# A decoder layer with hand-ordered engines: new orders for three groups of heads, and the first residual from the transposed x

### Which function is being tuned?

```python
# x: 32 sequences of 64 tokens x 512; 32 query heads, 8 kv heads, head size 128
def _L0_attn_ref(hidden_states, q_codes, q_scales, ...):
    q = hidden_states @ _dequant(q_codes, q_scales)      # (codes - 8) * scale per 128 rows
    k = hidden_states @ _dequant(k_codes, k_scales)
    v = hidden_states @ _dequant(v_codes, v_scales)
    ...
    q = _rope(q)
    k = _rope(k)
    ...
    scores = jnp.einsum('bhqd,bhkd->bhqk', q, k) * scale + mask[None, None]
    attn = jax.nn.softmax(scores, axis=-1)
    out = jnp.einsum('bhqk,bhkd->bhqd', attn, v)
    ...
    return out @ _dequant(o_codes, o_scales)
x = _layernorm(x + _L0_attn_ref(x, ...), axis=-1)
x = _layernorm(x + _L0_xattn_ref(ctx_4096, x, ctx_4096), axis=-1)
x = _layernorm(x + _L0_ffn_ref(x, ...), axis=-1)
```

### Which lines change?

The shared order AT, BEGIN and ONCE get new numbers; groups 0, 6 and 7 get tables of their own in OWN. The natural-order copy of x is no longer loaded: x arrives transposed with its tokens by tile, the projections read it by sequence, and the residual is four products a tile with x as the stationary operand. It stands behind group 0's last projection and opens the sum in `acc`.

```diff
 AT = {
-    "project": (0.00, 6.74, 13.04, 23.92, 34.07, 38.83, 40.90, 43.82, 63.53, 67.22, 76.86, 80.92),
-    "scale": (-46.63, -16.16, -8.01, 9.95, 19.64, 23.87),
+    "project": (0.00, 1.23, 4.00, 18.41, 25.64, 27.75, 40.51, 43.41, 50.10, 63.80, 71.54, 76.49),
+    "scale": (-36.98, -27.76, -19.12, 6.25, 10.41, 40.44),
...
-    "center_out": (127.87,),
-    "scale_low": (194.21,),
-    "scale_high": (210.25,),
+    "center_out": (149.65,),
+    "scale_low": (194.64,),
+    "scale_high": (217.08,),
...
-    "exp": (116.23, 118.62),
+    "exp": (125.43, 136.58),
...
-    "load": (152.34,),
+    "load": (34.26,),
 }
-BEGIN = (0.00, 96.30, 195.20, 293.42, 391.70, 489.90, 588.23, 686.58)
-ONCE = {"residual_0": 636.165, "residual_1": 734.445, "mask": 1.56, "context": 793.36, "context_turned": 959.65, "context_low": 858.63, "context_turned_low": 902.04}
+OWN = {
+    0: {
+        "project": (0.00, 10.98, 13.07, 42.02, 43.33, 48.55, 54.79, 58.39, 58.82, 67.83, 76.38, 114.65),
+        "scale": (-11.74, 8.05, 27.23, 41.48, 52.30, 61.69),
...
+        "scores": (161.06,),
...
+        "load": (-25.88,),
+    },
+    6: {
...
+        "center_out": (91.26,),
...
+    },
+    7: {
+        "project": (0.00, 18.23, 18.37, 32.38, 38.91, 47.78, 48.48, 69.23, 87.23, 90.61, 95.74, 102.34),
+        "scale": (-47.71, -24.40, -1.13, 26.49, 71.32, 98.56),
+        "sum": (-10.57, -5.14, 1.51, -0.84, 17.49, 20.09, 43.00, 46.85, 48.97,
+                51.51, 55.72, 57.29, 58.57, 66.75, 70.80, 70.79, 209.77, 214.19),
...
+        "center_out": (205.93,),
+        "scale_low": (245.76,),
+        "scale_high": (246.44,),
...
+        "swap_q": (40.46, 105.13),
...
+        "scores": (155.10,),
+        "top": (177.40,),
+        "exp": (167.10, 170.48),
...
+        "copy_p": (219.05,),
+        "values": (243.97,),
...
+    },
+}
+BEGIN = (0.00, 123.67, 227.87, 332.13, 436.41, 541.30, 638.64, 744.73)
+ONCE = {"residual_0": 122.67, "residual_1": 127.67, "mask": 8.06, "context": 730.66, "context_turned": 968.43, "context_low": 800.41, "context_turned_low": 997.71}
...
-    steps = [(BEGIN[g] + at, name, g, i) for name in names if name in AT for g in range(NKV) for i, at in enumerate(AT[name])]
+    steps = [(BEGIN[g] + at, name, g, i) for name in names if name in AT
+             for g in range(NKV) for i, at in enumerate(OWN.get(g, AT)[name])]
...
+        def by_sequence(columns):
+            return columns.rearrange("p (t a q) -> p a t q", t=TILES, q=SEQ)
...
-                if g == 2:
-                    sp.dma_start(r2[:], x_nat).then_inc(res_in, 16)
                 if g == 3:
-                    sp.wait_ge(k_rotated, g + 1)
+                    sp.wait_ge(residual_added, TILES)
                     sp.dma_start(c32, ctx_nat).then_inc(ctx_in, 16)
...
-                        nc.tensor.matmul(out, lhs, xh[:, c, :], start=True, stop=False)
-                        m = nc.tensor.matmul(out, lhs, xl[:, c, :], start=False, stop=True)
+                        nc.tensor.matmul(out, lhs, by_sequence(xh[:, c, :]), start=True, stop=False)
+                        m = nc.tensor.matmul(out, lhs, by_sequence(xl[:, c, :]), start=False, stop=True)
...
                     pe.wait_ge(consts, 1)
-                    pe.wait_ge(res_in, 16)
-                    nc.tensor.matmul(acc[j][:], ident_unit[:], r2[:, j, :], start=False, stop=False)
+                    pe.wait_ge(xl_ready, 2)
+                    for k in range(KC):
+                        ins = nc.tensor.matmul(acc[j][:, k * P:(k + 1) * P], x32[:, k, j * P:(j + 1) * P], ident_unit[:],
+                                               start=(k == 0), stop=False)
+                    ins.then_inc(residual_added, 1)
...
-                        begin, end = g == 0 and h == 0, g == NKV - 1 and h == REP - 1
-                        nc.tensor.matmul(acc[j][:], oh[:, par, j, h, :], high, start=begin, stop=False)
+                        end = g == NKV - 1 and h == REP - 1
+                        nc.tensor.matmul(acc[j][:], oh[:, par, j, h, :], high, start=False, stop=False)
...
-            "x_t": x[core].reshape(TOK, KC, P).transpose(2, 1, 0),
-            "x_nat": x[core][by_tile].reshape(TILES, P, HID).transpose(1, 0, 2),
+            "x_t": x[core][by_tile].reshape(TOK, KC, P).transpose(2, 1, 0),
```

More of the change, by code:

```diff
@@ L73 @@
 AT = {
-    "project": (0.00, 6.74, 13.04, 23.92, 34.07, 38.83, 40.90, 43.82, 63.53, 67.22, 76.86, 80.92),
-    "scale": (-46.63, -16.16, -8.01, 9.95, 19.64, 23.87),
-    "sum": (-4.52, 1.80, 6.24, 5.91, 9.49, 19.76, 24.58, 31.04, 33.91,
-            34.02, 38.05, 45.44, 45.52, 55.39, 61.47, 62.22, 64.50, 82.30),
-    "center": (-31.80, -3.70, 12.25),
-    "center_out": (127.87,),
-    "scale_low": (194.21,),
-    "scale_high": (210.25,),
-    "cross_k": (86.84,),
-    "cos_k": (70.43,),
-    "swap_k": (85.23,),
@@ L103 @@
-    "load": (152.34,),
-}
-BEGIN = (0.00, 96.30, 195.20, 293.42, 391.70, 489.90, 588.23, 686.58)
-ONCE = {"residual_0": 636.165, "residual_1": 734.445, "mask": 1.56, "context": 793.36, "context_turned": 959.65, "context_low": 858.63, "context_turned_low": 902.04}
+    "project": (0.00, 1.23, 4.00, 18.41, 25.64, 27.75, 40.51, 43.41, 50.10, 63.80, 71.54, 76.49),
+    "scale": (-36.98, -27.76, -19.12, 6.25, 10.41, 40.44),
+    "sum": (-13.02, -8.20, -1.93, -3.32, 1.68, 16.38, 19.42, 22.44, 28.93,
+            36.39, 39.56, 51.78, 43.73, 54.65, 65.68, 72.46, 72.66, 83.49),
@@ new lines @@
+    "center": (-29.78, -15.85, 27.67),
+    "center_out": (149.65,),
+    "scale_low": (194.64,),
+    "scale_high": (217.08,),
+    "cross_k": (79.20,),
+    "cos_k": (88.41,),
+    "swap_k": (84.11,),
+    "finish_k": (111.90,),
+    "cross_q": (10.03, 40.81),
+    "cos_q": (33.53, 94.25),
+    "swap_q": (2.98, 75.07),
+    "finish_q": (29.80, 70.47),
+    "scores": (141.84,),
+    "top": (139.60,),
+    "exp": (125.43, 136.58),
+    "inverse": (165.04,),
+    "normalise": (160.89,),
+    "turn_v": (196.92,),
@@ new lines @@
+    "copy_v": (159.41,),
+    "turn_p": (197.31,),
+    "copy_p": (159.20,),
+    "values": (225.22,),
+    "split_high": (189.17, 193.29),
+    "split_low": (229.15, 265.79),
+    "output": (267.54, 298.81, 320.56, 334.00),
+    "load": (34.26,),
+}
+OWN = {
+    0: {
+        "project": (0.00, 10.98, 13.07, 42.02, 43.33, 48.55, 54.79, 58.39, 58.82, 67.83, 76.38, 114.65),
+        "scale": (-11.74, 8.05, 27.23, 41.48, 52.30, 61.69),
+        "sum": (-46.44, 6.00, 17.97, 22.66, 26.42, 32.30, 32.93, 37.66, 56.73,
+                61.80, 76.86, 78.18, 81.63, 81.71, 86.92, 86.95, 100.70, 105.97),
+        "center": (-48.63, 6.11, 59.77),
+        "center_out": (180.85,),
+        "scale_low": (211.75,),
+        "scale_high": (241.01,),
+        "cross_k": (103.10,),
+        "cos_k": (98.02,),
+        "swap_k": (103.15,),
+        "finish_k": (133.73,),
+        "cross_q": (-2.54, 40.94),
+        "cos_q": (62.95, 111.12),
+        "swap_q": (45.37, 72.60),
+        "finish_q": (22.21, 106.96),
+        "scores": (161.06,),
+        "top": (158.07,),
+        "exp": (141.57, 155.32),
+        "inverse": (193.22,),
+        "normalise": (180.22,),
+        "turn_v": (216.64,),
+        "copy_v": (193.69,),
+        "turn_p": (222.47,),
+        "copy_p": (190.22,),
+        "values": (243.94,),
+        "split_high": (203.70, 217.82),
+        "split_low": (247.94, 281.23),
+        "output": (289.64, 320.32, 335.20, 352.22),
+        "load": (-25.88,),
+    },
+    6: {
+        "project": (0.00, 3.15, 3.45, 21.44, 32.60, 39.65, 51.02, 57.47, 58.11, 77.50, 92.42, 96.75),
+        "scale": (-42.09, -34.42, -0.62, 27.50, 33.65, 50.18),
+        "sum": (-7.18, 3.84, 10.84, -1.98, 6.73, 24.66, 33.55, 35.08, 35.73,
+                48.29, 50.98, 59.66, 61.76, 72.28, 77.50, 73.74, 85.83, 94.88),
+        "center": (-67.61, -16.06, 35.21),
+        "center_out": (91.26,),
+        "scale_low": (209.43,),
+        "scale_high": (233.40,),
+        "cross_k": (84.00,),
+        "cos_k": (84.56,),
+        "swap_k": (57.56,),
+        "finish_k": (95.81,),
+        "cross_q": (19.95, 60.02),
+        "cos_q": (44.02, 89.70),
+        "swap_q": (12.74, 78.06),
+        "finish_q": (40.94, 148.96),
+        "scores": (143.55,),
+        "top": (136.20,),
+        "exp": (156.33, 199.14),
+        "inverse": (168.62,),
+        "normalise": (231.57,),
+        "turn_v": (223.66,),
+        "copy_v": (231.81,),
+        "turn_p": (229.43,),
+        "copy_p": (227.87,),
+        "values": (255.00,),
+        "split_high": (262.64, 264.49),
+        "split_low": (212.55, 284.07),
+        "output": (265.03, 268.40, 293.69, 384.61),
+        "load": (26.54,),
+    },
[4 more added lines that the diff above has]
+                51.51, 55.72, 57.29, 58.57, 66.75, 70.80, 70.79, 209.77, 214.19),
+        "center": (-26.82, 16.39, 19.79),
+        "center_out": (205.93,),
+        "scale_low": (245.76,),
+        "scale_high": (246.44,),
+        "cross_k": (87.07,),
```

(28 more changed lines are left out.)

### What does the profiler show before the change?

How to read it: one execution, slowest core, us unless ns; L and a number is a source line. 1 busy time by engine, 2 the same in 40 slices (tenths; PEclk the granted TensorE clock), 3 DMA queues, 4 the chain that set the end, 5 groups by cost and what they waited for, 6 DMA issues and landing times.

```text
span 213.9 us, 4558 instructions; the slowest of 8 cores (210.3 to 213.9 us)
## 1 busy us (share of the span) xinstructions
PE 183.5 (86%) x1532; PEld 126.1 (59%) x1532; DVE 168.3 (79%) x368; ACT 139.4 (65%) x369; POOL 86.9 (41%) x99
## 2 busy tenths in 40 slices
PE   7178495879999999999999997899699888999970
PEld 2045273665766756766776755444377776787840
DVE  0458989899999999999989997356998986443384
ACT  2516649869879599598688597941699874433420
POOL 8305446255273473462362354327478731000002
PEclk9857998899999999999999999999999999999996
DMA  4999999999999999999992600003999950000002
GB/s 118 165 173 171 167 170 229 150 204 209 179 157 147 181 221 154 209 237 170 167 261 52 193 5 0 3 0 61 147 159 156 191 108 0 3 0 3 0 3 98
DMA packets 8086, 26.84 MB, mean 125 GB/s; under 512 B 1184, under 2 KB 1632, under 8 KB 8064
## 3 DMA queue, kind: packets, MB, share of 16 engines
q0 software_dynamic: 3744, 14.81, 41.5%
q1 hardware_dynamic: 3696, 11.35, 23.8%
q10 hardware_dynamic: 624, 0.39, 1.0%
HBM read 40.77 MB, written 0.59 MB: 193 GB/s over the span
## 4 chain that ended last, share of the span: by engine, by line
PE 72%; DVE 8%; issue 6%; ACT 6%; DMA 4%; POOL 2%; POOLq 0%; DVEq 0%; ACTq 0%
PE ring L859 11%; PE ring L860 10%; PE ps_s L892 6%; PE acc L877 5%; PE acc L879 5%; PE acc L878 5%; DMA w<-in_w_qkv 4%; PE ps_o L921 3%; PE acc L1016 2%; PE acc L989 2%; PE ring L967 2%; ACT prob L522 2%; PE acc L1017 2%; PE ring L1008 2%; PE ring L1007 2%
## 5 line engine op out<-in xcount | busy, mean ns | idle before, releaser
L859 PE MATMUL ring<-xh,w 128*128 128x256 f16 x192 | 48.7, 289 | 14.6 <-issue 8.5
L659 DVE SCALAR_TENSOR_TENSOR part<-ring,sc_qkv,part 128x256 f32<-128x256 f32 x96 | 45.1, 476 | 4.5 <-ACT part L503 3.9
L860 PE MATMUL ring<-xl,w 128*128 128x256 f16 x192 | 48.6, 289 | 0.0
L503 ACT ACTIVATE part<-ring,sc_qkv 128x256 f32<-128x256 f32 x48 | 22.9, 477 | 28.5 <-PE ring L860 28.3
L428 POOL TENSOR_TENSOR q_rot<-q_rot,q_sw 128x512 f32<-128x512 f32 x16 | 20.6, 1286 | 41.8 <-ACT q_sw L531 32.5
L859 PEld LDWEIGHTS ring<-xh,w 128*128 128x128 f16 x192 | 20.2, 105 | 27.0 <-issue 16.4
L350 POOL TENSOR_TENSOR q_js<-q_all,table 128x512 f32<-128x512 f32 x16 | 20.3, 1269 | 24.6 <-DVE q_all L659 23.9
L877 PE MATMUL acc<-wo,oh 128*128 128x512 f16 x64 | 24.3, 379 | 0.1
L879 PE MATMUL acc<-wo,ol 128*128 128x512 f16 x64 | 24.3, 379 | 0.0
L878 PE MATMUL acc<-wo_low,oh 128*128 128x512 f16 x64 | 24.3, 379 | 0.0
L860 PEld LDWEIGHTS ring<-xl,w 128*128 128x128 f16 x192 | 19.8, 103 | 4.3 <-issue 0.7
(11 more groups left out here) (143 smaller groups left out, 461.1 us busy)
## 6 DMA issues: line engine op xcount, KB each, us to landing
s_rows<-s_parts SPq DMA_DIRECT2D x8, 1024.0 KB, 18.7
w<-in_w_qkv POOLq DMA_DIRECT2D x6, 768.0 KB, 15.9
wo<-in_w_out POOLq DMA_DIRECT2D x8, 512.0 KB, 18.6
w<-in_w_ffn POOLq DMA_DIRECT2D x5, 768.0 KB, 18.5
w<-in_w_qkv POOLq DMA_DIRECT2D x6, 256.0 KB, 13.0
x<-in_x_t SPq DMA_DIRECT2D x2, 256.0 KB, 5.9
r<-in_x_nat SPq DMA_DIRECT2D x1, 512.0 KB, 19.0
x<-in_ctx_nat SPq DMA_DIRECT2D x1, 512.0 KB, 13.5
```

What stands on the lines that cost most here:

```text
L503: nc.scalar.activation(part[:, n % 3, 0, :], ring[2 * n % RING][:, 0:TOK], ACT.Copy, scale=sc_qkv[:, g, i, 0:1]).then_inc(act_scaled, 1)
L659: nc.vector.scalar_tensor_tensor(out, ring[(2 * n + c // 2) % RING][:, c % 2 * TOK:(c % 2 + 1) * TOK], sc_qkv[:, g, block_i, c:c + 1], par ...
L859: nc.tensor.matmul(out, lhs, xh[:, c, :], start=True, stop=False)
L860: m = nc.tensor.matmul(out, lhs, xl[:, c, :], start=False, stop=True)
```

### How fast was the old version?

| | before |
|---|---|
| median of 3 runs | 216.61 us (216.4 to 216.86) |
| the profiled execution's own time | 215.74 us |
| its span, slowest core | 213.9 us |
| PE busy | 183.5 us (86%) |
| DVE busy (VectorE) | 168.3 us (79%) |
| ACT busy (ScalarE) | 139.4 us (65%) |
| POOL busy (GpSimd) | 86.9 us (41%) |
| DMA | 26.84 MB, mean 125 GB/s |

### Faster or slower?

New time over old: 0.9949, so faster.

| | before | changed |
|---|---|---|
| median | 216.18 us (20 runs) | 215.26 us (20 runs) |
| ratio to before | | 0.9949, 95% interval 0.9927 to 0.9971 |
| profiled execution's own time | 215.74 us | 213.67 us |
| its span, slowest core | 213.9 us | 211.8 us |
| DMA | 26.84 MB | 26.32 MB |

What follows compares the result with a forecast made beforehand. PE and DVE, both nearly full in the middle groups, and the chain at the attention's ends were taken as bounds; 1.2 + 1.1 + 0.5 = 2.8 us off 216.6 gave 213.8 us, range 211.3 to 217.3.

Steps and rivals of the forecast that it cites:

- the moved residual: Packed stretch: two residual additions of 0.86 us leave for gaps in the first group; 1.72 us removed, 1.2 us counted.
- the second: Last group: output-weight centering behind the exponentials lets scores start earlier; 1.5 of 1.54 us, less 0.4, so 1.1 us.
- the third: Group 0: held by DVE, its work arranged anew, together with 512 KB less to load; 0.5 us gained.
- the 0.4 us taken off for a late centering: Last group: the late centering pushes the copy of the turned probabilities; 0.4 us deducted from the gain.
- its strongest way to the other side: All eight groups: an engine, DVE above all, waits in order half a microsecond each; 4 us lost, 217.8 us; slower 0.18.
- The middle groups' own order: Middle groups: order only shuffled; at 98 to 99% busy it can lose more than it can win; no separate size.

Runs made afterwards that it cites:

- the repeat: The changed kernel timed again as it is, nothing altered: 214.91 us, ratio 0.9962 (0.9922 to 1.0003) to the kernel before.

### Why was the prediction wrong in size, and where?

The forecast was 213.8 us, 2.8 us less than before: 1.2 us from the moved residual, 1.1 us from the last groups' orders and 0.5 us from group 0's. Measured were 215.26 against 216.18 us (ratio 0.9949, 0.9927 to 0.9971), some 1.1 us. The direction held, the size did not. The terms that failed are the second and the third.

**The main cause of the outcome: the moved residual is the whole gain, and the new orders add nothing to it that the timed runs show.** The residual alone, with every old order kept, took 214.25 us against 216.31 us (ratio 0.9923, 0.9893 to 0.9953). The whole change gave 0.9949, and 0.9962 (0.9922 to 1.0003) when timed again. The intervals overlap, so that the orders make it slower isn't shown; that they bring the forecast 1.6 us, 0.7%, isn't borne out.

**The residual, forecast at 1.2 us, gave some 1.7 us alone (1.0 to 2.3 us), and only a part of it came the way that was forecast.** The idea was that two additions of 0.86 us leave a stretch full on PE, with something kept back because VectorE is almost as full. That part was about right: 0.68 us came in the middle and 0.27 us in the tail of the six cores with an even clock. What was missed is the clock in the start, which shortened by 44.27 - 43.25 = 1.02 us (mean of the cores, one profiled execution each). On the one core of the kernel before whose clock did not fall at 20 to 44 us, the start took 43.25 us already. In the kernel before, PE was busy 2.24 of 4 us at 20 to 24 us on core 3, and the granted clock then fell to a mean of 0.64; with the residual's products in that gap PE was busy 2.97 us and the clock stayed at 1.00. This fall came on five cores before and on none with the residual moved, and accounts for about half of the 1.02 us. That the products kept the clock fits, but it is no rule that these runs show: core 5 of the kernel before was busy 2.24 us too and kept 1.00. The other half is a fall at 32 to 44 us, on five cores before and on one with the residual moved, behind gaps that did not change; its cause is open, and so this part of the gain was luck as far as the forecast goes. The Trainium skill, page "TensorE: Matmul & The Clock Gate", section "Why this matters for your kernels", advises against long idle gaps between bursts of matmuls; the gaps here were shorter than those, 1.08 us at most at 16 to 25 us on core 3, and the clock fell to 0.64 all the same.

**The last groups' orders, forecast at 1.1 us, gave 0.28 us in the tail (30.03 us with the residual alone, 29.75 us).** This step failed. The forecast took the 1.54 us that a centering of the output weights held on the chain as time to be won, and put it down to group 7's own order, which sets the centering behind the exponentials. But group 7's centering stood there in the kernel before too (at 136.39 us, the last exponential at 136.10). The one on the chain was group 6's, and group 6's order moved it, from 125.43 to 114.83 us on the slowest cores. For the same reason the 0.4 us taken off for a late centering had no ground: ScalarE's exponentials, centering and copies of group 7 follow each other as before. The gap did close: PE stood idle 1.48 us ahead of the last scores before, 1.59 us with the residual alone moved, and 0.06 us in the changed kernel. But from the values of group 5 to the last scores it took 15.96 us with the residual alone moved and 15.70 us in the changed kernel. PE's list has one more projection step (4 matmuls of 0.11 us) and one more output step (6 of 0.215 us) in that stretch, 1.7 us in all, against 1.5 us of the gap and 0.4 us of shorter stalls that are gone. The output step used to run behind the scores. There the changed kernel waits instead, 0.71 us for group 6's second scaling by VectorE and 0.69 us for the copy of the turned probabilities (core 3, PE):

```profile
131.94 0.39 PE L981 MATMUL acc<-wo,oh 128*128 128x512 f16 x1 [0.71 <-DVE wo L772]
137.75 0.48 PE L1025 MATMUL ps_o<-pt,vt 64*128 64x256 f32 x1 [0.69 <-ACT pt L655]
```

From the scores to the statistics nothing changed, 14.05 and 14.05 us. So a wait on the path was traded for work on the path. No run puts group 6's centering back. With group 7's centering moved into that stretch, where neither kernel had it, the scores waited 1.85 us and the kernel took 219.91 us (1.0163): in the new order there is no room for it.

**Group 0's order, forecast at 0.5 us for work "arranged anew", gave 0.1 to 0.4 us in the profiled executions (43.25 to 43.13 and 42.86 us) and nothing that the timed runs confirm.** This step failed as well: it took VectorE's list alone for the limit, and further ahead on its list VectorE met a transfer that had not landed. VectorE reached the first scaling of the output weights 3.8 us sooner (35.5 against 39.3 us on the slowest cores; 3.1 us on the mean of the cores, counted from the first projection), some 1.7 us of it because four steps that stood ahead of the scaling now stand behind it. That is ahead of the rows of scales, which land 18.6 to 20.3 us after their issue whether the next weights are asked for early or 16 us later and more. Core 3 of the changed kernel:

```profile
35.05 0.48 DVE L760 SCALAR_TENSOR_TENSOR v_all<-ring,sc_qkv,part 128x256 f32<-128x256 f32 x1
36.73 1.22 DVE L768 TENSOR_TENSOR wo_low<-wo,s_rows 128x2048 f16<-128x2048 f16 x1 [1.21 <-DMA s_rows<-s_parts]
37.88 0.42 DVE L721 TENSOR_SCALAR w<-w 128x1024 f16<-128x1024 f16 x1
```

and PE on the same core, where the clock falls after it, at 40.7 us:

```profile
38.00:40.00 2.00, 0.60 (x4) 0.32 (x4) 2.00 (x6) 1.54 (x4) 0.30 (x1) 1.00 1.16 184
40.00:42.00 2.00, 1.10 (x6) 0.82 (x7) 2.00 (x6) 0.00 (x0) 0.96 (x1) 0.68 0.93 131
42.00:44.00 2.00, 2.00 (x11) 1.73 (x9) 2.00 (x5) 0.96 (x2) 0.87 (x1) 0.50 0.96 139
```

The centering behind the scaling (L721) needs no scales and waits all the same. That the wait brings the fall of the clock is not shown: in this execution the clock fell on the three cores with the longest waits (1.50, 1.21 and 1.11 us on cores 0, 3 and 5), but on cores 0 and 5 it fell at 34.4 and 35.2 us, before their waits began at 35.4 and 36.0 us, and in the repeat the longest wait, 0.82 us, had no fall behind it. The Trainium skill, page "PSUM — Partial Sum Buffer", section "Engine vs sequencer instructions", calls the queues of ScalarE, VectorE and GpSimd strict FIFO; the trace agrees, with 1.21 us of idle VectorE. The prediction did name an in-order wait of VectorE as its strongest way to the other side, but spread over all eight groups; it came once, in the first. How much hangs on this place: with the scaling 1.8 us of work earlier the kernel took 218.09 us (1.0081), 2.6 us more than the changed kernel on the same chip by the ratios; with the scaling ten steps later than in the changed kernel, with no wait left, it took 214.08 us (0.9903, 0.9879 to 0.9927).

**The middle groups' own order was held to be only shuffled.** It was: 59.16 and 59.20 us against 59.04 us with the old order.

Open: what the new orders give on the average core and lose on the slowest. Averaged over the cores and all executions, the residual alone took 211.2 us, the whole change 211.2 and 211.0 us. But the slowest core, which is what is timed, was 1.5 us above that mean with the residual alone and 2.2 and 2.4 us with the whole change. In 16 of its 32 executions some core had a mean clock of 0.955 or less (a bound chosen after the fact); these took 214.7 to 218.4 us, the others 213.2 to 216.9 us. With the residual alone that came in none of 7, with the scaling ten steps later in none of 6, with group 0's request for weights 16 us later or more in 2 of 9. So the slowest core loses by the clock. That the wait for the scale rows (0 to 1.5 us from core to core) is behind it fits the better ratio with the scaling late, but the executions are few and not all on one chip, and where the clock fell is known only for the profiled ones: it is argued and not shown.

### What carries over to other kernels?

Before a step on the chain is put down to a table of numbers, sort the list and see which group's step it is. A wait that a new order takes off the chain is a gain only if nothing else moves into its place: count the work of each engine's list ahead of the next gate before and after, as well as the gap. In a fixed list, a step that needs a transfer should stand behind the time at which the transfer lands on the slowest core, since a list that runs sooner meets the same landing with a wait. Work taken from a packed stretch is best put where PE idles ahead of more matmuls: it costs little there, and the clock may stay up behind it. And look at all cores: a fall of the clock on one of eight sets the time.

### What did the runs show of the hardware that was not expected?

- Two microseconds of PE idle cost nearly four: with group 7's centering ahead of the swap of k PE stood idle 1.85 us ahead of the last scores, the clock fell to 0.50 on all eight cores at 129 to 141 us (on core 7 for about 7 us), and the tail grew by 3.8 us (mean of the cores).
- The same idle time does not bring the same clock: in the kernel before, PE was busy 2.24 of 4 us at 20 to 24 us on cores 3 and 5, and in the next 4 us the granted clock was 0.64 on core 3 and 1.00 on core 5.
- The rows of output scales, 1024 KB, took 18.6 to 20.3 us from issue to landing, with 1280 KB of weights issued at 8 to 11 us on the other queue and with the same weights issued 16 us later or more. The first 768 KB of these landed at 43.0 to 45.4 us when issued early, and at 42.6 to 45.3 us when issued late. The transfers before the rows land, in the changed kernel at 22 to 28 us (queue: packets, MB, share of 16 engines' time):

```profile
q0 software_dynamic: 112, 0.56, 55.0%
q1 hardware_dynamic: 107, 0.44, 41.9%
```

  The two queues split the engines about evenly. In the kernel before they do the same, 0.57 and 0.44 MB. The Trainium skill, page "DMA: Bandwidth & Descriptors", section "Queues, rings and completion order", has each engine take turns between its queues; the trace agrees, with those shares.
